# FP4 feed-forward with cross-attention: adjacent blocks, paired f16 scales in PSUM, gating on ScalarE and GpSimd

### What is the reference?

```python
x = x + xattn(layernorm(x), ctx)            # 16 heads of 32, 77 context rows, f32
x = x + ffn(layernorm(x))                   # 512 -> 1408 -> 512

def fp4_quant_dequant(x):                   # along the last axis, BLOCK = 16
    xb = x.reshape(shape[:-1] + (shape[-1] // BLOCK, BLOCK))
    scale = jnp.maximum(jnp.max(jnp.abs(xb), axis=-1, keepdims=True) / 6.0, 1e-12)
    idx = jnp.searchsorted(_MID, jnp.abs(xb / scale))
    return (_GRID[idx] * jnp.sign(xb) * scale).reshape(shape)

def fp4_linear(x, w):
    return jnp.einsum('bsk,nk->bsn', fp4_quant_dequant(x), fp4_quant_dequant(w))

gate = fp4_linear(x, w_gate)
y = fp4_linear(x, w_up)
h = jax.nn.silu(gate) * y
return fp4_linear(h, w_down)
```

### Which lines change?

- The host leaves the model and inner dimensions in their order, so a block's 16 values are adjacent; the access patterns follow.
- The tables of high and low f16 scales hold every scale twice, as one 32-bit word. The high words lie in the place of the reciprocals, so the tables wait for the GpSimd products of the group. ScalarE copies a unit's words into the PSUM slot `sq` (`w_place`), and VectorE's two f16 products read them there, in pairs.
- All 24 gatings, before one VectorE instruction from PSUM, become a ScalarE copy of the up half with its scale into SBUF (`ups`) and a GpSimd product with the silu (`gated_by_pool`, in the kernel before but not called).
- No h chunk is scaled by VectorE; GpSimd scales all six.
- The order of calls on every engine, of the loads, of the PSUM banks and of the buffer slots is new.

```diff
-def blocks(ap, run):
-    return ap.rearrange("p (g k b) -> p g k b", k=BLK, b=run)
-def per_block(scales, run):
-    return scales.rearrange("p (g b) -> p g b", b=run).unsqueeze(2) \
-        .to_broadcast([P, scales.shape[1] // run, BLK, run])
+def blocks(ap):
+    return ap.rearrange("p (b k) -> p b k", k=BLK)
+def per_block(scales):
+    return scales.unsqueeze(2).to_broadcast([P, scales.shape[1], BLK])
+def in_pairs(ap):
+    return ap.rearrange("p (b k two) -> p b k two", k=BLK // 2, two=2)
+def pair_per_block(words):
+    pairs = words.bitcast(F16).rearrange("p (b two) -> p b two", two=2)
+    return pairs.unsqueeze(2).to_broadcast([P, words.shape[1], BLK // 2, 2])
+def twice(scales):
+    return scales.unsqueeze(2).to_broadcast([P, scales.shape[1], 2])
 def block_maxima(nc, dve, u, n):
-    run = u.runs[n]
-    nc.vector.tensor_reduce(u.amax[n].rearrange("p (g b) -> p g b", b=run),
-                            u.values[n].rearrange("p (g k b) -> p g b k", k=BLK, b=run),
-                            AX.X, ALU.max, apply_absolute_value=True).then_inc(u.amax_done, 1)
+    nc.vector.tensor_reduce(u.amax[n], blocks(u.values[n]), AX.X, ALU.max, apply_absolute_value=True) \
+        .then_inc(u.amax_done, 1)
...
-SCALED_BY_DVE = {("h", 1), ("h", 3)}
+SCALED_BY_DVE = frozenset(())
-GATED_BY_POOL = frozenset()
+GATED_BY_POOL = frozenset((n, t) for n in range(NCH) for t in range(TILES))
...
-        w_steps_high, w_steps_low = [sb(f"w_steps_{what}", [P, UNITS * UW // BLK - GU_RUN], F16)
-                                     for what in ("high", "low")]
+        w_words = sb("w_words", [P, 2, (UNITS * UW - D) // BLK])
...
+                rec = w_words[:, 0, :] if kind == "w" else sb(f"{kind}_rec", [P, sum(counts)])
...
+        def placed_words(u):
+            count = w_units.values[u].shape[1] // BLK
+            return sq_ps[:, SQUARES["words", u][0], 0:2 * count].rearrange("p (part b) -> p part b", part=2)
...
             def w_tables(k):
+                for u in SCALE_GROUPS[k]:
+                    pool.wait_ge(w_units.normed, nth("w_over_scale", u))
...
-                nc.gpsimd.tensor_tensor(tops, w_split[:, 0:size], w_rest[:, 0:size], ALU.subtract) \
+                nc.gpsimd.tensor_tensor(tops, twice(w_split[:, 0:size]), twice(w_rest[:, 0:size]), ALU.subtract) \
...
-                nc.gpsimd.tensor_tensor(rests, scales, tops, ALU.subtract).then_inc(tables_ready[k], 1)
+                nc.gpsimd.tensor_tensor(rests, twice(scales), tops, ALU.subtract).then_inc(tables_ready[k], 1)
...
+            def w_place(u):
+                free_squares("words", u)
+                act.wait_ge(w_units.rounded, nth("w_rounded", u))
+                act.wait_ge(tables_ready[scale_group(u)], 1)
+                nc.scalar.activation(placed_words(u), words_of(u), ACT.Copy).then_inc(words_placed, 1)
...
             def w_high(u):
                 slot, before = HALVES["w", u]
-                dve.wait_ge(w_units.rounded, nth("w_rounded", u))
-                dve.wait_ge(tables_ready[scale_group(u)], 1)
+                dve.wait_ge(words_placed, nth("w_place", u))
                 need(dve, half_turned[slot], 16 * before)
-                run = w_units.runs[u]
-                nc.vector.tensor_tensor(blocks(halves_of("w", u, 0), run), blocks(steps_of(u), run),
-                                        per_block(table_of(w_steps_high, u), run), ALU.mult).then_inc(high["w"], 1)
+                nc.vector.tensor_tensor(in_pairs(halves_of("w", u, 0)), in_pairs(steps_of(u)),
+                                        pair_per_block(placed_words(u)[:, 0]), ALU.mult).then_inc(high["w"], 1)
...
-            load_ctx()
+            load_x(1)
             load_x(0)
-            load_x(1)
-            load_wk()
+            load_u(6)
+            load_u(2)
             load_wq()
...
-    tokens = np.asarray(x).reshape(CORES, TOKENS, D)[:, :, model]
+    tokens = np.asarray(x).reshape(CORES, TOKENS, D)
```

More of the change, by code:

```diff
@@ L150 @@
[L150 to L163, removed]
@@ new lines @@
+    "h_bound": (1, 0, 3, 4, 2, 5),
+    "h_factors": (1, 0, 3, 4, 2, 5),
+    "h_high": (0, 1, 3, 4, 2, 5),
+    "h_inverse": (1, 0, 3, 4, 2, 5),
+    "h_low": (0, 1, 3, 4, 2, 5),
+    "h_maxima": (1, 0, 3, 4, 2, 5),
+    "h_over_scale": (1, 0, 3, 4, 2, 5),
+    "h_round": (0, 1, 3, 4, 2, 5),
+    "h_rounded": (0, 1, 3, 4, 2, 5),
+    "h_squares": (0, 1, 3, 4, 2, 5),
+    "h_times_scale": (0, 1, 3, 4, 2, 5),
+    "h_turn": (0, 1, 3, 4, 2, 5),
+    "largest_weights": (0, 1, 2),
+    "load_u": (6, 2, 9, 4, 1, 0, 3, 5, 10, 8, 7, 15, 16, 11, 12, 13, 14),
@@ L254, with __init__ @@
 class Units:
-    def __init__(self, kind, values, runs, amax, rec, gain, sems):
-        self.kind, self.values, self.runs, self.amax, self.rec, self.gain = kind, values, runs, amax, rec, gain
+    def __init__(self, kind, values, amax, rec, gain, sems):
+        self.kind, self.values, self.amax, self.rec, self.gain = kind, values, amax, rec, gain
         self.amax_done, self.div_done, self.rec_done, self.normed = sems[0:4]
@@ L313, in over_scale @@
     pool.wait_ge(u.rec_done, u.nth("inverse", n))
-    nc.gpsimd.tensor_tensor(blocks(u.values[n], u.runs[n]), blocks(u.values[n], u.runs[n]),
-                            per_block(u.rec[n], u.runs[n]), ALU.mult) \
+    nc.gpsimd.tensor_tensor(blocks(u.values[n]), blocks(u.values[n]), per_block(u.rec[n]), ALU.mult) \
         .then_inc(u.normed, 1)
@@ L337, in times_scale @@
     pool.wait_ge(u.rounded, u.nth("rounded", n))
-    nc.gpsimd.tensor_tensor(blocks(u.values[n], u.runs[n]), blocks(u.values[n], u.runs[n]),
-                            per_block(u.amax[n], u.runs[n]), ALU.mult) \
+    nc.gpsimd.tensor_tensor(blocks(u.values[n]), blocks(u.values[n]), per_block(u.amax[n]), ALU.mult) \
         .then_inc(u.scaled, 1)
@@ L344, in times_scale_from @@
     dve.wait_ge(u.rounded, u.nth("rounded", n))
-    nc.vector.tensor_tensor(blocks(u.values[n], u.runs[n]), blocks(sq, u.runs[n]),
-                            per_block(u.amax[n], u.runs[n]), ALU.mult).then_inc(u.scaled_dve, 1)
+    nc.vector.tensor_tensor(blocks(u.values[n]), blocks(sq), per_block(u.amax[n]), ALU.mult) \
+        .then_inc(u.scaled_dve, 1)
 def program(nc, x, ctxT_in, wqT, b_q, wkT, b_k, wvT, b_v, woT, b_o, ffn_w, out):
@@ L415, in program, with units @@
             at += width
-        def units(kind, values, runs, gain):
+        def units(kind, values, gain):
             counts = [v.shape[1] // BLK for v in values]
@@ L429, in units @@
                             for t in (amax, rec)]
-            return Units(kind, values, runs, amaxes, recs, gain, sems), amax
+            return Units(kind, values, amaxes, recs, gain, sems), amax
         def flat(ap):
@@ L638, in out_rows @@
                 sp.dma_start(by_partition(out)[:, t, :], x_res[:, t, :]).then_inc(st_out, 16)
-            load_ctx()
+            load_x(1)
             load_x(0)
-            load_x(1)
-            load_wk()
+            load_u(6)
+            load_u(2)
             load_wq()
-            load_wv()
-            load_u(1)
-            load_u(8)
-            load_u(7)
-            load_u(2)
-            load_u(10)
             load_u(9)
             load_u(4)
+            load_u(1)
+            load_ctx()
+            load_wk()
+            load_u(0)
             load_bv()
+            load_wv()
+            load_wo()
             load_u(3)
-            load_u(6)
+            load_u(5)
+            load_u(10)
+            load_u(8)
             load_bo()
-            load_u(0)
-            load_u(5)
-            load_wo()
-            w_turn(1)
-            w_turn(0)
+            load_u(7)
+            w_turn(0)
+            w_turn(2)
+            w_turn(3)
+            w_turn(7)
+            w_turn(5)
+            y_turn(0)
+            w_turn(9)
+            y_turn(1)
+            load_u(15)
+            w_turn(10)
+            w_turn(1)
+            load_u(16)
+            y_turn(2)
+            y_turn(3)
+            load_u(11)
+            load_u(12)
+            w_turn(6)
+            w_turn(4)
+            load_u(13)
             w_turn(8)
             load_u(14)
-            w_turn(9)
-            w_turn(3)
-            w_turn(5)
-            w_turn(4)
-            y_turn(1)
-            y_turn(0)
-            w_turn(2)
-            y_turn(2)
-            w_turn(6)
-            load_u(11)
-            load_u(13)
-            load_u(12)
-            w_turn(7)
-            w_turn(10)
-            load_u(15)
-            load_u(16)
-            y_turn(3)
+            h_turn(0)
             w_turn(11)
-            h_turn(0)
-            w_turn(13)
-            h_turn(2)
+            w_turn(12)
+            h_turn(1)
             w_turn(14)
@@ L744, in w_tables @@
             def w_tables(k):
-                scales, tops, rests = [group_columns(t, k) for t in (w_amax, w_steps_high, w_steps_low)]
+                scales, *words = [group_columns(t, k) for t in (w_amax, w_words[:, 0, :], w_words[:, 1, :])]
```

(473 more changed lines are left out.)

593 lines of the change are left out of this document (175 added, 418 removed), and 47 rows, old and new, of tables (FILL_ORDER, HALF_ORDER, SILU_ORDER, SQUARE_ORDER).

### Where does the old version spend its time?

How to read it: one execution, slowest core, us unless ns; L and a number is a source line. 1 busy time by engine, 2 the same in 40 slices (tenths; PEclk the granted TensorE clock), 3 DMA queues, 4 the chain that set the end, 5 groups by cost and what they waited for, 6 DMA issues and landing times. The chain is left out here.

```text
span 221.6 us, 2711 instructions; the slowest of 8 cores (216.0 to 221.6 us)
## 1 busy us (share of the span) xinstructions
PE 178.0 (80%) x809; PEld 107.5 (49%) x809; DVE 184.1 (83%) x255; ACT 111.8 (50%) x274; POOL 108.8 (49%) x78
## 2 busy tenths in 40 slices
PE   6349994999799887794899796999698767898493
PEld 6349583988578445551344332444244433343141
DVE  0140999979998989999999999899889999989513
ACT  2050355538979994933387363336485446252200
POOL 5020059997960430065465034425937994854400
PEclk9955899569999999559999999999799999999889
DMA  6999999500001245914624879700000496673724
GB/s 69 283 365 305 339 299 206 230 0 3 0 3 36 59 99 104 242 33 95 142 49 99 191 163 279 172 0 1 3 0 0 95 186 145 148 175 68 173 58 189
DMA packets 54582, 28.28 MB, mean 128 GB/s; under 512 B 50779, under 2 KB 50907, under 8 KB 54056
## 3 DMA queue, kind: packets, MB, share of 16 engines
q1 hardware_dynamic: 54280, 28.11, 50.6%
q10 hardware_dynamic: 288, 0.00, 0.1%
HBM read 14.48 MB, written 1.05 MB: 70 GB/s over the span
## 5 line engine op out<-in xcount | busy, mean ns | idle before, releaser
L985 PE MATMUL tp<-gu,xT 128*128 128x512 f16 (+1 forms) x288 | 60.2, 368 | 11.9 <-DVE w_raw L1627 7.6
L314 POOL TENSOR_TENSOR w_raw<-w_raw,w_rec 128x1024 f32<-128x1024 f32 (+1 forms) x17 | 38.7, 2295 | 32.0 <-DVE w_rec L309 32.0
L985 PEld LDWEIGHTS tp<-gu,xT 128*128 128x128 f16 x288 | 27.9, 99 | 44.1 <-issue 13.3
L321 ACT ACTIVATE sq<-w_raw 128x1024 f32<-128x1024 f32 (+1 forms) x23 | 22.8, 993 | 21.5 <-DVE w_raw L332 8.9
L283 DVE TENSOR_REDUCE w_amax<-w_raw 128x64 f32<-128x1024 f32 (+1 forms) x17 | 31.6, 1873 | 1.1 <-DMA w_raw<-in_ffn_w 1.0
L1000 PE MATMUL sc<-dnT,gu 128*128 128x512 f16 x99 | 24.1, 394 | 5.1 <-DMA dnT<-half 2.9
L326 DVE SCALAR_TENSOR_TENSOR w_raw<-sq,w_raw 128x1024 f32<-128x1024 f32 (+1 forms) x23 | 26.8, 1165 | 1.5 <-ACT sq L321 1.5
L332 DVE SCALAR_TENSOR_TENSOR w_raw<-sq,w_raw 128x1024 f16<-128x1024 f32 (+3 forms) x21 | 24.1, 1150 | 0.1
L1000 PEld LDWEIGHTS sc<-dnT,gu 128*128 128x128 f16 x99 | 9.7, 100 | 17.9 <-issue 4.4
L1518 DVE TENSOR_TENSOR half<-w_raw,w_steps_high 128x1024 f16<-128x1024 f16 (+1 forms) x17 | 17.1, 1005 | 1.4 <-POOL w_steps_low L757 1.3
L972 PE MATMUL tp<-wo,aT 128*128 128x512 f32 x32 | 16.8, 672 | 1.1 <-ACT aT L1131 1.1
(11 more groups left out here) (113 smaller groups left out, 292.4 us busy)
## 6 DMA issues: line engine op xcount, KB each, us to landing
w_raw<-in_ffn_w SPq DMA_DIRECT2D x16, 512.0 KB, 17.8
x_res<-in_x SPq DMA_DIRECT2D x2, 512.0 KB, 9.2
dnT<-in_wkT SPq DMA_DIRECT2D x1, 1024.0 KB, 11.6
gu<-in_wqT SPq DMA_DIRECT2D x1, 1024.0 KB, 14.0
dnT<-in_wvT SPq DMA_DIRECT2D x1, 1024.0 KB, 15.2
wo<-in_woT SPq DMA_DIRECT2D x1, 1024.0 KB, 20.9
out<-x_res SPq DMA_DIRECT2D x4, 256.0 KB, 2.0
gu<-half SPq DMA_TRANSPOSE x17, 3.8
```

The source lines that it names most:

```text
L314: nc.gpsimd.tensor_tensor(blocks(u.values[n], u.runs[n]), blocks(u.values[n], u.runs[n]), per_block(u.rec[n], u.runs[n]), ALU.mult) \
L321: nc.scalar.activation(sq, u.values[n], ACT.Square, scale=ROUND_K ** 0.5).then_inc(u.squared, 1)
L985: last = nc.tensor.matmul(bank_of(name)[:, 0:width], yT[:, a, c, t * P:(t + 1) * P], gu[:, units_[0]:units_[-1] + 1, w, :, c * P:(c + 1) * P],
```

### What were the times without the change?

| | before |
|---|---|
| measured time, median of 3 (range) | 223.06 us (222.38 to 223.63) |
| the profiled execution: time, span | 223.43 us, 221.6 us |
| busy TensorE, VectorE, ScalarE, GpSimd | 178.0, 184.1, 111.8, 108.8 us |
| mean granted TensorE clock, core 7 | 0.908 |
| HBM read | 14.48 MB |
| chain that ended last, VectorE / TensorE / DMA | 10% / 4% / 2% of the span |

### What was predicted before the run?

VectorE was taken to set the pace from 40 to 205 us; maxima (17 us), products (10) and gatings (10) leave it, together 37 us, of which half, about 20 us, reaches the end: 203 us, range 193 to 216.

### Did it help?

New time over old: 0.9077, so faster.

The changed kernel took 204.33 us (202.37 to 214.65, 4 runs) against 223.33 us. Their ratio is 0.9077 (0.9025 to 0.9129), which is 202.2 us on the 222.7 us that the kernel before took in the later comparisons, a gain of 20.5 us; it leaves out two slower runs of the four, of 205.88 and of 214.65 us, of which only the second shows a much lower clock (0.84 and 0.83 on cores 0 and 1).

A forecast was written before the change was run, and what follows sets the result against it.

The forecast's parts named there:

- VectorE's new busy time: VectorE over the span: 184 us busy less 37 us (maxima 17, products 10, gatings 10) falls to about 147 us.
- The contention: VectorE's f16 products beside GpSimd products: scales in PSUM end the slowdown, 32.9 us become about 23, 10 us saved.
- Half of it reaches the end: Whole kernel: half of the 37 us taken off VectorE shortens the kernel, about 20 us.
- Reordering: First 40 us (transfers) and last 15 us (last transposes and products): new orders change these by a few us.
- What was added: ScalarE's copies add 18 us, to about 130; GpSimd's products, doubled tables and scalings add 25 us, to about 134.
- TensorE becomes the tightest: After the change, TensorE, at 178 us busy, becomes the tightest engine.
- stretched by a low clock: TensorE's 178 us busy: part of it is lengthened by a low clock; no size given.
- The other side: One PSUM slot, 44 holdings instead of 27, and gating by two engines make VectorE wait: about 228 us; slower, chance 0.06.

### Why was the prediction right?

- **The cause.** The kernel got 9.2% faster because VectorE, which set the pace from 40 to 205 us, lost 37 us of 184, under orders of calls that let it use them. With its three dearer forms put back under the new orders it was again busy 183.6 us, and the kernel took 228.4 us, 26.5 us more than the changed kernel. With maxima at a stride alone it lost 13 us, with the products' scales in SBUF alone 13 us, with the gating on VectorE alone 4 us. The orders are needed as well: the adjacent layout and the products from PSUM under the old orders, with the gating on VectorE, left the kernel at 223.1 us.
- **VectorE's new busy time** was predicted as 147 us and is 147.5. Its terms were read rightly: the maxima of 1024 take 1.20 us (predicted 1.2, before 1.92), the products 0.68 us each and 22.6 us in all (predicted 23, before 32.9), the gatings nothing. That the sum is met to 0.5 us is partly luck. Two scalings of h chunks, 1.22 us each, left VectorE too and were not in the sum, and durations of instructions that overlap at their ends were subtracted from a busy time that counts the overlap once.
- **The contention** was read from two durations of one product, 0.68 us with GpSimd idle and 2.57 us beside a GpSimd product. Right in kind: with nothing but the scales' place moved from PSUM back to SBUF the products of 1024 took 1.12 and 1.04 us on the mean, and one of them ended 0.54 us behind the GpSimd product that it had met. As the difference to the kernel before it was priced at 10 us and measured 10.3. In the new kernel more hangs on it, 14.5 us of VectorE's time and 13 us of the kernel's. GpSimd's 24 gatings are part of that: without them, with VectorE gating (and its maxima at a stride), the products from SBUF took 33.6 us in all instead of 36.6.
- **"Half of it reaches the end".** The sum, 20 us, met the 20.5 us that were measured, but the share is wrong, and what hid that is luck. Under the new orders 36 us of VectorE's time are worth 26.5, three quarters and not half. Against this stands a loss that the prediction did not have: with VectorE's old costs the new orders, with the added copies and tables, took 6 us more than the kernel before (228.4 against 222.7 us). 26.5 less 6 is the gain.
- **Reordering** was given "a few us" at the start and the end, and that is what is seen there: nothing in the first 50 us, 2 us behind the last gate/up. For the middle it was given no price, and there it decides: with the gating on VectorE in both, the new orders made the kernel 17 us shorter than the old ones (206.2 against 223.1 us), part of which may be the places that the 17 copies got in the old ones.
- **What was added** was overpriced: the copies of scales take 0.28 us, not 0.4; ScalarE is at 124.4 us, not 130, GpSimd at 116.7, not 134. Most of GpSimd's error, 14 to 15 us by the rows of its products, is that these became cheaper, 1.93 us instead of 2.36 for 1024 values with a scale per block, which the prediction did not foresee.
- **TensorE becomes the tightest**: yes from 120 to 160 us, 19.9 of every 20. From 160 to 180 us it is GpSimd, busy 19.45 of 20 us with the gatings and h scalings that it was given among its work, and the chain that ended last runs through it from 151 to 172 us, which the prediction did not name. Part of TensorE's 178 us was "stretched by a low clock": at a granted clock of 0.947 instead of 0.908 (the upper level is 2.4 GHz, the lower 1.2) the same 809 matmuls are busy 168 us. Whether the higher clock only follows from the shorter waits or gave part of the gain, no run separates.
- **The other side** was that waits for the one PSUM slot make it 228 us. That did not come about, but the waits did in part. VectorE waits 2.0 us for the copies of scales, and its waits for squares of weight and h units, which use the same slot, grew from 1.5 to 9.3 us; how much of that is the slot and how much ScalarE's other work is not shown. With the adjacent layout and the products from PSUM under the old orders, the copies put in where they fitted, VectorE waited 10.8 us for the copies, ScalarE 17.3 us for products that still read the slot (2.6 us in the changed kernel), and the kernel took 223.1 us, as before the change.

### What carries over to other kernels?

Before an elementwise instruction is priced, look at the minimum and the maximum of its durations and not at the mean: one that takes 0.68 or 2.57 us by what another engine does may be held up by it, and moving one small operand to PSUM, here for 17 copies of 0.28 us, may end it for both engines. Keep the values of a reduction adjacent in SBUF even if the host has to lay them out so: 1.20 us against 1.90 for 1024 values. Time taken off the busiest engine reached the end here at three quarters, but only in an order that hides the new hand-over: a slot that two engines pass back and forth more often can eat the whole gain.

### What did the runs show of the hardware that was not expected?

- GpSimd's product of 1024 f32 values with one scale per block takes 1.93 us when the 16 values of a block and their one scale follow each other (the scale is read sixteen times in a row), and 2.36 us when 32 blocks' scales are read in turn. It takes 1.93 us as well where VectorE's maxima are slow again, and under the old orders, so it is the pattern and not less contention.
- VectorE's f16 product keeps its 0.68 us for 1024 values when its second operand is read from PSUM in pairs, each pair the same 16-bit scale twice, repeated eight times for a block.
- The collision of the two engines is felt on both sides: beside products that read two operands from SBUF, GpSimd's gating of 256 values took 0.85 us on the mean instead of 0.73.
- It can be far longer than one product. In the kernel before with adjacent maxima, a VectorE instruction on two int32 values per partition, with one tensor operand, took 6.02 us instead of 0.17: it ended 0.03 us behind a series of six GpSimd instructions that followed each other without a pause. In the kernel before it took 1.74 us.
